# Transposing the normalized token blocks on TensorE in every chunk of a fused Hawk and RWKV block

**Profiler page.** The page is one execution under the profiler, slowest core; times in us unless marked ns, Lnnn a source line. Parts: engine busy times, 40 slices in busy tenths (PEclk is TensorE's granted clock), DMA queues, the critical chain, the costliest instruction groups (busy, mean ns, idle before and its releaser), DMA issues.

```text
span 1365.3 us, 18126 instructions; the slowest of 8 cores (1359.9 to 1365.3 us)
## 1 busy us (share of the span) xinstructions
PE 1337.4 (98%) x6208; PEld 607.1 (44%) x6208; DVE 728.3 (53%) x691; ACT 713.9 (52%) x767; POOL 174.8 (13%) x329
## 2 busy tenths in 40 slices
PE   3999999999999999999999999999999999999999
PEld 2444344444444444444444444444444444444444
DVE  4664067753276427874337624678335740676633
ACT  5656487740065767782026476866104655878300
POOL 2111010111111111111111111011111111101110
PEclk9999999999999999999999999999999999999999
DMA  8889999778532572347842274235775233223573
GB/s 200 196 164 149 182 191 208 172 100 167 177 99 76 124 231 72 74 77 119 182 170 78 78 186 158 77 64 91 132 184 175 78 89 97 72 80 53 82 144 119
DMA packets 82938, 176.37 MB, mean 129 GB/s; under 512 B 33056, under 2 KB 33056, under 8 KB 82848
## 3 DMA queue, kind: packets, MB, share of 16 engines
q0 software_dynamic: 35328, 100.68, 38.0%
q1 hardware_dynamic: 47520, 74.52, 18.9%
HBM read 181.46 MB, written 34.60 MB: 158 GB/s over the span
## 4 chain that ended last, share of the span: by engine, by line
PE 95%; DMA 2%; ACT 1%; issue 1%; DVE 1%; SPq 0%; DVEq 0%; ACTq 0%
PE pb L338 95%; DMA xn<-xtn 2%; DVE bst L410 0%; DMA xt_sb<-xt 0%; ACT xtn L570 0%; ACT xn L290 0%; ACT L579 0%; ACT al L642 0%; PE pb L349 0%; SPq L816 0%; ACT L664 0%; SPq L843 0%; ACT tt L664 0%; ACT sd L579 0%; DVE rstd L426 0%
## 5 line engine op out<-in xcount | busy, mean ns | idle before, releaser
L338 PE MATMUL pb<-y,ring 128*128 128x512 bf16 x2304 | 499.8, 380 | 3.2 <-ACT tt L664 3.2
L338 PEld LDWEIGHTS pb<-y,ring 128*128 128x128 bf16 x2304 | 225.7, 98 | 276.6 <-issue 5.9
L338 PE MATMUL pb<-xn,ring 128*128 128x512 bf16 x1536 | 335.5, 381 | 4.9 <-ACT xn L290 4.9
L338 PEld LDWEIGHTS pb<-xn,ring 128*128 128x128 bf16 x1536 | 150.8, 98 | 188.0 <-issue 9.1
L338 PE MATMUL pb<-xs,ring 128*128 128x512 bf16 x1024 | 226.2, 379 | 0.0
L449 DVE SCALAR_TENSOR_TENSOR tmp<-u,cv,tmp 128x1024 f32<-128x1024 bf16 x96 | 123.3, 1285 | 119.8 <-ACT tmp L620 114.7
L615 ACT ACTIVATE u<-pb 128x1024 bf16<-128x1024 f32 x48 | 49.3, 1026 | 257.7 <-PE pb L338 257.7
L338 PE MATMUL pb<-gg,ring 128*128 128x512 bf16 x768 | 169.0, 379 | 0.0
L338 PEld LDWEIGHTS pb<-xs,ring 128*128 128x128 bf16 x1024 | 100.2, 98 | 120.8
L700 ACT ACTIVATE tt<-pb 128x1024 f16<-128x1024 f32 x32 | 32.3, 1023 | 165.0 <-PE pb L338 165.0
L439 DVE SCALAR_TENSOR_TENSOR xs<-xn,cv,sh 128x1024 bf16<-128x1024 bf16 x32 | 41.1, 1285 | 143.1 <-ACT sh L599 143.0
(11 more groups left out here) (69 smaller groups left out, 955.2 us busy)
## 6 DMA issues: line engine op xcount, KB each, us to landing
xa<-x SPq DMA_DIRECT2D x32, 512.0 KB, 8.2
out<-xa SPq DMA_DIRECT2D x31, 512.0 KB, 5.8
xt_sb<-xt SPq DMA_DIRECT2D x27, 512.0 KB, 6.8
ring<-lwi_s POOLq DMA_DIRECT2D x36, 384.0 KB, 3.4
ring<-lwg_s POOLq DMA_DIRECT2D x36, 384.0 KB, 3.4
ring<-wo POOLq DMA_DIRECT2D x32, 384.0 KB, 5.7
ring<-wi_s POOLq DMA_DIRECT2D x36, 256.0 KB, 3.0
ring<-wg_s POOLq DMA_DIRECT2D x36, 256.0 KB, 2.9
```

The costliest lines, as they stand in the source:

```text
L338: mm = e.matmul(psum[n % 4][:, h * HT:(h + 1) * HT], w[:, k * 128:(k + 1) * 128], moving(k, h), start=(k == 0), stop=(k == nk - 1))
```

**Old kernel.**

- median of 3 runs: 1365.67 us (1363.53 to 1371.39)
- the profiled execution's own time: 1366.91 us
- its span, slowest core: 1365.3 us (cores 1359.9 to 1365.3)
- TensorE matmul busy: 1337.4 us, 98%, 6208 instructions
- VectorE busy: 728.3 us, 53%
- ScalarE busy: 713.9 us, 52%
- GpSimd busy: 174.8 us, 13%
- granted TensorE clock, mean of a core: 0.998 to 1.000

**Reference program.**

```python
xn = layernorm(x)                                  # (8, 4096, 1024), no affine part
# branch 1 (Hawk, hidden size 1536)
gate, u = xn @ Wg.T, xn @ Wi.T
y = causal_depthwise_conv4(u) + conv_b
ig = sigmoid(y @ lru_Wi.T + lru_bi)
rg = sigmoid(y @ lru_Wg.T + lru_bg)
alpha = exp(-8 * softplus(lam) * rg)
h = scan(alpha, sqrt(1 - alpha**2 + 1e-6) * ig * y)   # h_t = alpha_t h_(t-1) + b_t
a = (gelu(gate) * h) @ Wo.T
# branch 2 (RWKV channel mix); x_prev is xn shifted by one token
xr = mu_r * xn + (1 - mu_r) * x_prev
xk = mu_k * xn + (1 - mu_k) * x_prev
f = sigmoid(xr @ W_r.T) * (relu(xk @ W_k.T)**2 @ W_v.T)
out = x + a + f
```

**Change tried.** TensorE transposes the blocks of the later chunks too. In every chunk but the last, eight of the tail's steps get one more piece of work: one block of the next chunk is transposed at the end of each of them, by eight matmuls with the identity into the PSUM tile that is next in turn, and ScalarE copies it to `xn`. The transposing transfers and their semaphores go. Statistics, square roots and normalizations of the next chunk move with it: the first three blocks' square roots come late in the gate stage, the others come one by one in the tail.

For the first chunk GpSimd normalizes all eight blocks, each behind one issue of a weight; the scales are worked out for blocks in sets of up to two; ScalarE makes all the copies out of PSUM. The constants that need exponential and logarithm are worked out after the first stage. The first stage of every chunk starts with the first halves of four pairs, then their second halves; in the first chunk the transposes of blocks 4 to 7 stand between those first halves.

```diff
-LN_SETS = ((0, 3), (3, 4), (4, 7), (7, 8))
+LN_FIRST = ((0, 1), (1, 3), (3, 5), (5, 7), (7, 8))
+LN_SETS = ((0, 3), (3, 4), (4, 5), (5, 6), (6, 7), (7, 8))
+A_ORDER = [(k, j, h) for h in range(2) for j in range(2) for k in "ug"]
+A_ORDER += [(k, j, h) for j in range(2, NH) for h in range(2) for k in "ug"]
...
# tail_steps(last)
         if s >= LAG:
             step.append(("o", s - LAG))
+        if not last and 1 <= s < 1 + NB:
+            step.append(("t", s - 1))
...
+    def first_banks(b):
+        banks = pb.rearrange("p (b j n) -> p b j n", b=8, j=4)
+        if b < 4:
+            lo = 4 + 2 * (b % 2)
+            return banks[:, lo:lo + 2]
+        return banks[:, 1:4:2]
...
     def xn_landed(e, c, h):
-        if c == 0:
-            for b in ((2, 3), (5, 7))[h]:
-                first_evicted(e, b)
-            return
-        for b in (4 * h + 2, 4 * h + 3):
-            n = NB * (c - 1) + b
-            e.wait_ge(d_tp[n % N_XTN], landed(n, N_XTN))
+        e.wait_ge(a_ev, 8 * c + 4 * h + 4)
...
# TensorE
         def transpose_first(b):
             normalized(e, 0, b)
-            if b >= 2:
-                first_evicted(e, b - 2)
+            if b >= 5:
+                e.wait_ge(a_ev, b)
+            elif b >= 2:
+                e.wait_ge(a_ev, b - 1)
...
+        def transpose(c, n, b):
+            normalized(e, c + 1, b)
+            banks_free(c, n)
+            for j in range(ND):
+                mm = e.matmul(psum[n % 4][:, j * 128:(j + 1) * 128],
+                              normal(b)[:, j * 128:(j + 1) * 128], ident[:, :],
+                              start=True, stop=True)
+                if j % 4 == 3:
+                    mm.then_inc(p, 1)
...
+            for kind, j, h in A_ORDER:
+                if j == 0 and kind == "u":
+                    xn_landed(e, c, h)
+                if c == 0 and h == 0 and j < 2:
+                    first = 2 * j + (kind == "g")
+                    if first == 1:
                         transpose_first(4)
+                    elif first == 2:
                         transpose_first(5)
                         transpose_first(6)
+                    elif first == 3:
                         transpose_first(7)
+                group(c, 2 * j + (kind == "g"), "wi" if kind == "u" else "wg", j, h,
+                      lambda k, h: xnv(c, k, h * HT, HT), None)
...
# VectorE, tail of chunk c
                     if kind == "v":
                         gated(c, j)
+                        if not last and 4 <= s <= NB:
+                            scales(c + 1, s - 1, s)
...
+                if not last and 3 <= s < NB:
+                    stats(c + 1, s)
...
# ScalarE
         def normalize(c, b):
             e.wait_ge(v_ln, ln_set(c, b))
-            if i >= NB + N_XTN:
-                n = i - NB - N_XTN
-                e.wait_ge(d_tp[n % N_XTN], landed(n, N_XTN))
+            if b >= N_XTN:
+                e.wait_ge(p, NG * (c - 1) + pair_done(p_t_of(c - 1, "t", b - N_XTN)))
...
+        def evict_block(c, b):
+            n = p_t_of(c - 1, "t", b)
+            e.wait_ge(p, NG * (c - 1) + pair_done(n))
+            e.activation(xn_tiles(c, 0, ND, 16 + b * BT, BT),
+                         psum[n % 4].rearrange("p (j n) -> p j n", j=ND), AF.Copy
+                         ).then_inc(a_ev, 1)
...
             for j in range(ND):
                 square_k(c, j)
-                if j == 2:
-                    deviation(c + 1, 0, 3)
-                elif 3 <= j < 6:
-                    normalize(c + 1, j - 3)
...
+                if hi == 10 and not last:
+                    deviation(c + 1, 0, 3)
+            for s, step in enumerate(TAILS[last]):
                 for kind, j in step:
                     if kind == "r":
                         tanh_r(c, j)
+                if last:
+                    continue
+                if 4 <= s <= NB:
+                    deviation(c + 1, s - 1, s)
+                if 1 <= s <= NB:
+                    normalize(c + 1, s - 1)
+                if 2 <= s <= NB + 1:
+                    evict_block(c + 1, s - 2)
...
# GpSimd's queue of weights, m counts the weights of a chunk
-                if c == 0 and m < 3:
-                    normalize_first((1, 3, 5)[m])
-                    e.wait_ge(d_f[(2, 4, 7)[m]], 16)
+                if c == 0 and m < 5:
+                    e.wait_ge(d_f[(0, 2, 4, 6, 7)[m]], 16)
...
                 e.dma_start(wview(c, nm, j), src.ap()[j * 128:(j + 1) * 128, :]
                             ).then_inc(d_w[s], 16)
+                if c == 0 and m < RING:
+                    normalize_first(m)
+                    if m + 1 == RING:
+                        normalize_first(NB - 1)
...
# SyncE
-        def transpose_block(c, b):
-            normalized(e, c, b)
-            e.dma_start_transpose(xn_tiles(c, 0, ND, 16 + b * BT, BT), normal(b)
-                                  ).then_inc(d_tp[b % N_XTN], 16)
```

More of the change, by code:

```diff
@@ L36, with tail_steps @@
 P_K, P_L, P_TAIL = 24, 32, 56
-def tail_steps():
+def tail_steps(last):
     steps = [[("r", j) for j in range(AHEAD)]]
@@ L49, in tail_steps, with half_done @@
             step.append(("o", s - LAG))
+        if not last and 1 <= s < 1 + NB:
+            step.append(("t", s - 1))
         steps.append(step)
     return steps
-TAIL = tail_steps()
-LN_SETS = ((0, 3), (3, 4), (4, 7), (7, 8))
[L57 to L62, removed]
+TAILS = {last: tail_steps(last) for last in (False, True)}
+LN_FIRST = ((0, 1), (1, 3), (3, 5), (5, 7), (7, 8))
+LN_SETS = ((0, 3), (3, 4), (4, 5), (5, 6), (6, 7), (7, 8))
+A_ORDER = [(k, j, h) for h in range(2) for j in range(2) for k in "ug"]
+A_ORDER += [(k, j, h) for j in range(2, NH) for h in range(2) for k in "ug"]
+P_TS = {}
+for _last, _steps in TAILS.items():
+    _all = [t for _step in _steps for t in _step]
+    P_TS[_last] = {t: P_TAIL + i for i, t in enumerate(_all)}
+NP = P_TAIL + len(P_TS[False])
 NG = 2 * NP
-def first_done(n):
+def half_done(n, h):
     if n < P_K:
-        return 4 * (n // 2) + n % 2 + 1
-    return 2 * n + 1
+        return A_ORDER.index(("ug"[n % 2], n // 2, h)) + 1
+    return 2 * n + h + 1
 def pair_done(n):
-    if n < P_K:
-        return 4 * (n // 2) + n % 2 + 3
-    return 2 * n + 2
+    return half_done(n, 1)
 def weight_order():
@@ L86, in weight_order @@
         o += [("lwi", j, P_L + 2 * j), ("lwg", j, P_L + 2 * j + 1)]
-    for step in TAIL:
-        o += [("w" + kind, j, P_T[kind, j]) for kind, j in step]
+    for step in TAILS[True]:
+        o += [("w" + kind, j, (kind, j)) for kind, j in step]
     return o
@@ L102, in build_program, with p_t_of @@
     assert S % T == 0
+    def p_t_of(c, kind, j):
+        return P_TS[c + 1 == NCH][kind, j]
     nc = bass.Bass("TRN2", target_bir_lowering=False)
@@ L144, in build_program @@
     nmr = sb("nmr", [128, NB], F32)
-    psum = [stack.enter_context(nc.psum_tensor(f"pb{i}", [128, T], F32))
-            for i in range(4)]
+    pb = stack.enter_context(nc.psum_tensor("pb", [128, 4 * T], F32))
+    psum = [pb[:, i * T:(i + 1) * T] for i in range(4)]
     def sem(name):
@@ L156, in build_program @@
     d_xt = [sem(f"d_xt{s}") for s in range(N_XT)]
-    d_tp = [sem(f"d_tp{s}") for s in range(N_XTN)]
     d_xa = [sem(f"d_xa{s}") for s in range(N_XA)]
@@ L172, in build_program @@
     v_ln = sem("v_ln")
-    v_ev = sem("v_ev")
     v_cc = sem("v_cc")
@@ L256, in tokens_landed @@
             e.wait_ge(d_xt[n % N_XT], landed(n, N_XT))
-    def on_gpsimd(b):
-        return b in (1, 3, 5)
     def normalized(e, c, b):
[L263 to L267, removed]
-        else:
[L269 to L290, removed]
+        if c == 0:
+            e.wait_ge(g_xtn, b + 1)
+        else:
+            e.wait_ge(a_xtn, NB * (c - 1) + b + 1)
+    def first_banks(b):
[4 more added lines that the diff above has]
+        return banks[:, 1:4:2]
     def ln_set(c, b):
-        if c == 0:
-            return b + 1
-        return NB + 4 * (c - 1) + [lo <= b < hi for lo, hi in LN_SETS].index(True) + 1
+        sets = LN_SETS if c else LN_FIRST
+        n = [lo <= b < hi for lo, hi in sets].index(True) + 1
+        return n if c == 0 else len(LN_FIRST) + len(LN_SETS) * (c - 1) + n
     def xn_landed(e, c, h):
-        if c == 0:
-            for b in ((2, 3), (5, 7))[h]:
-                first_evicted(e, b)
-            return
-        for b in (4 * h + 2, 4 * h + 3):
-            n = NB * (c - 1) + b
-            e.wait_ge(d_tp[n % N_XTN], landed(n, N_XTN))
+        e.wait_ge(a_ev, 8 * c + 4 * h + 4)
     def tensor_program(e):
@@ L323, in banks_free @@
             else:
-                kind, j = T_P[n]
-                e.wait_ge({"r": a_tr, "v": v_e, "o": v_o}[kind], 8 * c + j + 1)
+                kind, j = [t for t, m in P_TS[c + 1 == NCH].items() if m == n][0]
+                if kind == "t":
+                    e.wait_ge(a_ev, 8 * (c + 1) + j + 1)
+                else:
```

(137 more changed lines are left out.)

**Forecast.** TensorE was taken as the bound, busy from 36 us on except 3.2 us. Blocks +12.7, wait -3.2, start -3.5 gave +6.0 us, about +5 with somewhat cheaper blocks: 1370.5 us, range 1365 to 1377.

**After the run.** The kernel now needs 0.56% more time.

The changed kernel takes 1373.06 us (median of 6 runs, 1372.62 to 1374.66) against 1364.85 us before: a ratio of 1.0056, with a 95% interval of 1.0035 to 1.0077. That is 8.2 us slower. It lies in the range that was given, on the upper side, and just over the bound of 0.5% that the likeliest case was to keep; the interval holds that bound, so the runs do not settle on which side of it the change lies. In some executions of the kernel before and of one experiment the cores of one die showed a lower clock and the time was 1441 to 1640 us; times and ratios here are of the others.

What follows compares the result with a forecast made beforehand.

Steps and rivals of the forecast that it cites:

- the range that was given: Whole kernel: a time of 1365 to 1377 us, around a predicted 1370.5 us.
- the likeliest case: Whole kernel: no change, a time within 0.5% of before, chance 0.58; slower by over 0.5% had 0.37.
- What bounds the kernel: From 36 us on: TensorE always busy in the stretches shown except 3.2 us, so work added there lengthens the span.
- The price of the blocks: Tails: 24 added blocks of 8 transposing matmuls at 0.53 us each, +12.7 us, all on the path.
- the price thought likely for a settled clock: Tails: 0.46 us a block, an estimate, instead of 0.53, making the whole sum +4.3 us.
- No waits in the tails: Tails: evictions into xn, normalizations and ScalarE table changes stand beside steps of 7 to 12 us of matmuls; no wait expected.
- The 1390 us that the forecast named: Tails: the kernel's time if a wait of a microsecond came in each step.
- The removed wait: Between 120 and 170 us: TensorE's 3.2 us idle behind a 26.77 us transposing transfer goes, -3.2 us.
- The start: First chunk: second halves begin unchanged at 32.46 us with two more half groups done; at most 4.5 us, taken as -3.5.

**Why the prediction had the direction right and the size short.**

A chunk of tokens passes four stages on TensorE: the first (u and gate), k, the two gates, and the tail. The change puts the transposes of the next chunk's blocks into the tail, where transfers had moved them beside the matmuls.

The main cause of the slowdown is TensorE's own time for the transposes: 24 blocks of 8 matmuls, 56 ns each, 10.74 us on an engine that is the bottleneck in every stage but the start. With only two of the eight matmuls in each block, and everything else of the change in place, the kernel took 1365.69 us instead of 1373.06; with the new tails on the old start it took 1374.73 against 1364.85 before.

- **What bounds the kernel: right.** The forecast said that after the start TensorE is busy in every microsecond, so that an added matmul adds its time and relieved transfers give nothing back. Stage by stage that is what came: behind the start, the first stages, k stages and gates of all chunks last what they did but for one gate stage on one core, and the three tails with blocks 100.27 us instead of 96.69.
- **The price of the blocks: right in kind, somewhat too high.** Forecast 24 x 0.53 = 12.7 us, from a pair of blocks in the start, and 11 us at the price thought likely for a settled clock; measured 3 tails x 3.58 = 10.74 us, 0.448 a block. The pair was misread rather than slowed by the clock: its line lasts 1.06 us but reaches into the next one, which begins 0.89 us after it, 0.445 a block. The Trainium skill, page "TensorE: Matmul & The Clock Gate", section "Wait — 56ns, not 53.3ns?", states that warm matmuls (at the higher clock) follow one another every 55.6 ns with 128 columns and every 215.7 ns with 512. This case's trace agrees: 56 ns, and 3.45 us / 16 = 215.6 ns.
- **No waits in the tails: right.** The forecast took it that normalizations, statistics and copies would stand beside the steps' matmuls. ScalarE was 43 us longer busy (756.8 us against 713.9), and TensorE waited for none of it. The 1390 us that the forecast named for a wait of a microsecond in each step adds 24 us to the time before and leaves out the rest of its own sum.
- **The removed wait: right as a mechanism, too large as a term.** Forecast: 3.2 us, taken from the traced core. In that execution the core was the slowest of eight, and the only one on which a gate waited noticeably behind a transposing transfer; its gate stage lasted 129.39 us, the seven others' 124.3. Removing the wait brings the time down only to the next slowest core. With the new tails on the old start, where the wait is removed and the start is not touched, the time rose by 9.9 us, 0.9 us less than the tails' 10.74. The cores agree: over all executions the slowest stood 2.1 us above the median core before, and 1.2 us so. The wait's worth is about 1 us.
- **The start: the step that failed.** Forecast: 3.5 us, because the matmuls over the chunk's second half of tokens would begin where they did, at 32.46 us, with two more half groups (8 matmuls each over the first half) done. The half groups were priced rightly: 16 x 0.216 = 3.4 us. The unchanged beginning was wrong: over the eight cores the second halves began at 37.3 us against 34.2 (medians), so 3.1 of the 3.4 us were lost. The 32.46 us came from the earliest core of before, which was also one of three on which the granted clock then fell to 1.2 GHz for part of the next four microseconds (0.57 in the mean); that cost these cores 1.7 us (81.1 against 79.4 us from there to the k stage), and in four profiles with the new start no core had it, against 7 of 16 cores in two with the old start. In all, the k stage of the first chunk began 0.8 us earlier. With the new start alone the kernel took 1363.32 us against 1364.85, a ratio whose interval (0.9977 to 1.0005) holds 1; with the new tails in both, the new start took 1373.06 us and the old one 1374.73. So it is worth about 1 to 1.7 us. Why the second halves came later is open in part. One delay is seen: GpSimd, now the only engine that normalizes the first chunk, waits in its order for the tokens of later blocks and issues a weight before it normalizes the fourth block, whose scales were ready 1.7 us earlier on the core looked at. With that normalization put first it followed its scales after 0.4 us, but the kernel took 1372.83 us against 1373.06, no gain clear of noise. Blocks 5 to 8 follow one another through one pair of PSUM banks, with one wait of 1.3 us in the trace; and the weights, issued earlier, may delay the later tokens. Neither was tried by itself.

The corrected sum: 10.7 us for the blocks, 0.9 less for the wait, 1 to 1.7 less for the start, gives 8.1 to 8.8; measured were 8.2 us. Forecast were 12.7 - 3.2 - 3.5 = 6.0, or about 5. That the time fell within the range is in part luck: both gains were put two to four times too high, and the overpriced blocks made up for some of it. The rest carried the slowdown from the forecast 0.4% to 0.56%.

The Trainium skill, page "VectorE: DVE Perf Modes", section "Rules for kernel authors", advises TensorE for a 128x128 transpose if PSUM will do as its destination. On this kernel, bound by TensorE, transposing there cost 10.74 us, where the transfers had cost seven of eight cores of the profiled execution nothing and the time about 1 us.

**What to carry to other kernels.**

Before work moves from a transfer to an engine, ask which of the two the end waits for: a slow transfer beside a full TensorE was nearly free, a fast matmul on it cost its whole time. Read the price of a piece of work from the distance to the next start, not from a duration that overlaps the next. A wait read from the slowest core is worth its full length only if the other cores have it too, and a start read from one core may be the earliest of all; look at both on all cores before they enter a sum. And when a rearranged start is to save time, do not take it that the next step begins where it did: follow the first block through every queue that it now passes, in the order in which that queue's engine executes.

**What the hardware showed beside this.**

- A gap on TensorE cost more than its length. On the core of before that waited 3.23 us, the granted clock then fell to a mean of 0.64 between the wait's end and 170 us, so part of it at 1.2 GHz, and the gate stage grew by 129.39 - 124.32 = 5.07 us. The windows before the wait, in it, and behind it:

```profile
155.00:162.00 7.00, 7.00 (x33) 3.01 (x31) 0.00 (x0) 0.54 (x1) 0.00 (x0) 1.00 1.32 97
162.00:165.30 3.30, 0.07 (x2) 0.06 (x2) 0.00 (x0) 3.27 (x4) 0.00 (x0) 1.00 1.23 279
165.30:170.00 4.70, 4.70 (x15) 1.80 (x16) 1.28 (x1) 4.61 (x5) 1.05 (x2) 0.64 1.01 291
```

- Shorter idle stretches did not always keep the clock. On the same core idle stretches of 0.5, 0.6 and 1.5 us came before the fall at 32 us; on core 4 the last two before its second halves were 0.9 and 1.5 us, and its clock stayed at 1.00. What decides between the two was not tried.
- One transposing transfer of a block of 256 KB took between 2.8 and 26.8 us to land on that core, with a median of 9.2 among the eight of the first chunk. The four that were issued between 131 and 167 us, while tokens, weights and stored weights were also in flight, took 12.6 to 26.8 us; the four behind them took 2.8 to 5.8 us.
